# Attention with a mixture of experts on one core: the first copy of the weighted sums moves from behind the second exponential of its pair to between the two

## The diff under test

Position 0 in place of 1 puts the copy of side 0 behind the exponential of unit 0, ahead of that of unit 1. It still waits until TensorE has finished side 0 of the last key block. The copy of side 1 stays behind the exponential of unit 3, and TensorE's order is untouched.

```diff
         TURN_AT = HALF + 5
         OWN_TURN = 5
-        OUT_COPY, OUT_TURN, OUT_SEEN = (1, 3), 13, 11
+        OUT_COPY, OUT_TURN, OUT_SEEN = (0, 3), 13, 11
         SIDE = HQ // 2
```

## The program it belongs to

```python
x = L0_attn_x
xn = _layernorm(x, axis=-1)
x = x + attn(xn, W_kqv) + ffn(xn, ...)          # ffn: 8 experts, 2 per token, and a shared one
# attn
k_, q_, v_ = jnp.split(xn @ W_kqv.T, 3, axis=-1)   # each to (B, H, S, 16)
rel = pos[None, :] - pos[:, None]
bias = alibi_slopes(H)[:, None, None] * rel
score = jnp.einsum('bhsd,bhnd->bhsn', q, k) / scale + bias[None]
attn = jax.nn.softmax(score, axis=-1)
out = jnp.einsum('bhsn,bhnd->bhsd', attn, v)
```

## Baseline

| | |
|---|---|
| median of 3 runs | 2458.93 us (2458.88 to 2464.11) |
| span of the profiled execution | 2465.2 us (this execution took about as long as the slowest of the three, 2464.11 us) |
| TensorE matmuls busy | 2399.8 us, 97% of the span |
| VectorE busy | 1899.4 us, 77% |
| ScalarE busy | 1561.3 us, 63% |
| exponentials, L1379 | 2048, 1109.2 us busy, 1125.9 to 2457.1 us from the start |
| copies of the weighted sums, L1367 | 128, median 379 ns each |
| L1430 in the chain that ended last | 23% of the span |
| L1418 in that chain | 18% |
| L1405 in that chain | 9% |

### Profiler output for the unedited kernel

How to read it: one execution, slowest core, us unless ns; L and a number is a source line. 1 busy time by engine, 2 the same in 40 slices (tenths; PEclk the granted TensorE clock), 3 DMA queues, 4 the chain that set the end, 5 groups by cost and what they waited for, 6 DMA issues and landing times.

```text
span 2465.2 us, 53774 instructions
## 1 busy us (share of the span) xinstructions
PE 2399.8 (97%) x19426; PEld 1490.7 (60%) x19426; DVE 1899.4 (77%) x2889; ACT 1561.3 (63%) x3276; POOL 782.9 (32%) x901
## 2 busy tenths in 40 slices
PE   8999999996999999989999999999999999999998
PEld 7888888886999999963333333333333333333333
DVE  6666566655556555568999999999999999999994
ACT  3333333333343333315888888888888888888888
POOL 2222323225242222210113333333333333333333
PEclk9999999997999999987999999999999999999999
DMA  6999877771332222232425343434344443435321
GB/s 189 185 166 176 172 129 148 140 120 35 87 98 76 76 75 76 77 74 47 84 49 103 62 88 71 87 72 84 74 79 80 74 85 72 87 67 91 64 58 40
DMA packets 177924, 229.05 MB, mean 93 GB/s; under 512 B 42828, under 2 KB 127436, under 8 KB 177656
## 3 DMA queue, kind: packets, MB, share of 16 engines
q1 hardware_dynamic: 153048, 172.02, 37.6%
q0 software_dynamic: 22448, 50.56, 8.6%
q10 hardware_dynamic: 2176, 3.02, 0.3%
HBM read 131.47 MB, written 93.66 MB: 91 GB/s over the span
## 4 chain that ended last, share of the span: by engine, by line
PE 52%; DVE 2%; DMA 1%; ACT 0%; issue 0%; SPq 0%; DVEq 0%; ACTq 0%
PE p_o L1430 23%; PE p L1418 18%; PE p L1405 9%; PE p L1442 1%; DVE part L1255 1%; DMA q_op<-m_row 1%; PE p L1411 1%; ACT probs L1379 0%; SPq L1144 0%; ACT o_sb L1367 0%; DVE neg L1263 0%; DVE att L1282 0%; DVE att L1302 0%; ACT o_t L1357 0%; DVE rec L1279 0%
## 5 line engine op out<-in xcount | busy, mean ns | idle before, releaser
L1255 DVE TENSOR_REDUCE part<-p 128x2 f32<-128x1024 f32 x1024 | 1237.8, 1221 | 79.9 <-PE p L1405 64.8
L1379 ACT ACTIVATE probs<-p 128x512 f32<-128x512 f32 x2048 | 1109.2, 596 | 159.6 <-PE p L1418 122.8
L1405 PE MATMUL p<-k_op,q_op 50*128 50x512 f32 x2048 | 757.2, 461 | 14.0 <-DVE part L1255 10.9
L1418 PE MATMUL p<-q_op,k_op 51*128 51x512 f32 x2048 | 756.5, 451 | 1.9 <-DMA q_op<-m_row 0.7
L1430 PE MATMUL p_o<-probs,v_op 128*32 128x256 f32 x8192 | 657.4, 392 | 5.1 <-ACT o_sb L1367 1.3
L1418 PEld LDWEIGHTS p<-q_op,k_op 51*128 51x128 f32 x2048 | 312.6, 186 | 417.3 <-ACT probs L1379 355.9
L1430 PEld LDWEIGHTS p_o<-probs,v_op 128*32 128x32 f32 x8192 | 163.3, 108 | 359.7 <-ACT probs L1379 285.0
L1405 PEld LDWEIGHTS p<-k_op,q_op 50*128 50x128 f32 x2048 | 307.0, 189 | 29.3 <-DVE part L1255 26.1
L1206 POOL TENSOR_TENSOR att<-o_t,rec 128x256 f32<-128x256 f32 x63 | 39.0, 618 | 809.1 <-DVE rec L1271 809.1
L828 POOL DMA_INDIRECT xe<-xn_scratch,ids x135 | 146.3, 1083 | 340.4 <-DMA ids<-lists_scratch 309.9
L921 ACT ACTIVATE gated_e<-p_gate 128x352 f32<-128x352 f32 x135 | 62.8, 465 | 194.9 <-PE p_gate L859 115.6
(11 more groups left out here) (186 smaller groups left out, 4052.7 us busy)
## 6 DMA issues: line engine op xcount, KB each, us to landing
k_op<-qk_scratch SPq DMA_DIRECT2D x192, 128.0 KB
q_op<-qk_scratch SPq DMA_DIRECT2D x192, 128.0 KB
yr_scratch<-x SPq DMA_DIRECT2D x135, 128.0 KB
qk_scratch<-k_op SPq DMA_DIRECT2D x32, 512.0 KB
qk_scratch<-q_op SPq DMA_DIRECT2D x32, 512.0 KB
v_scratch<-v_op SPq DMA_DIRECT2D x16, 1024.0 KB
v_op<-v_scratch SPq DMA_DIRECT2D x32, 512.0 KB
x<-in_x SPq DMA_DIRECT2D x16, 512.0 KB
```

The costliest lines, as they stand in the source:

```text
L1255: v.tensor_reduce(part[c_ % 2][:, kh, :, qb], p1[use % 2][:], AX.X, ALU.max, negate=True).then_inc(s["s1_read"], 1)
L1379: a.activation(probs[kb % 4][:, h], p2[use % 3][:], ACT.Exp).then_inc(s["s2_read"], 1)
L1405: return t.matmul(p1[use % 2][:, x], q_op[u][lo:lo + S1_ROWS, pair, q0:q0 + P], k_op[u][lo:lo + S1_ROWS, pair, kh * 512:(kh + 1) * 512], s ...
L1418: t.matmul(p2[use % 3][:], k_op[u][lo:lo + S2_ROWS, pair, kb * P:(kb + 1) * P], q_op[u][lo:lo + S2_ROWS, pair, half * HQ:(half + 1) * HQ], ...
```

## On the chip

Slower: a run takes 0.85% more time than it did.

| | before | changed |
|---|---|---|
| median, first comparison (4 runs each) | 2460.05 us | 2482.3 us (2477.77 to 2483.29) |
| ratio, 95% interval | | 1.0085 (1.0068 to 1.0102) |
| ratio, second comparison (20 and 5 runs) | | 1.0064 (1.0040 to 1.0089) |
| span of the profiled execution | 2465.2 us | 2476.0 us |
| first to last exponential | 1331.2 us | 1346.9 us |

The change makes the kernel slower, by 0.64% in one comparison and by 0.85% in the other; the intervals overlap.

The account below looks back on a forecast made before the run. TensorE was taken to bound attention. Each half wins 0.12 us, then loses it again and 0.13 us more; 63 x 0.13 = 8.2 us gives 2467 us, 0.3% slower, range 2459 to 2474 us.

Parts of the forecast that it names:

- TensorE bounds attention, with no slack to win a delay back: Attention: TensorE works almost without a gap, so what delays it once delays the end.
- The wait of the second products for the first copy, now gone, is worth 0.12 us a half: Start of a half: products follow after 1.24 us instead of 1.36, winning at most 0.12 us.
- The first copy starts 0.03 us behind the first products' end, so the third products come 0.13 us late: Start of a half: copy starts about 1796.95, second copy ends 1799.08, products behind unit 5 start 1799.22 instead of 1799.09.
- The third products wait for the second copy, and for nothing else: Behind unit 5: products overwrite what the second copy reads, so they start 0.14 us behind its end.
- The rival that the prediction named: Behind unit 5: turn of maxima holds the products, 0.12 us a half kept, 2451 us; faster by over 0.2% had chance 0.10.
- The delay ends with the third products: Start of a half: the loss counted is 0.13 us at the products behind unit 5, with no later term.

Follow-up runs that it names:

- second comparison: No further edit: the changed kernel run once more against the kernel before; 2483.19 us against 2465.05 us, ratio 1.0064 (1.0040 to 1.0089).

## Looking back

### Why the prediction was wrong

The prediction was 2467 us, 0.3% slower, in a range up to 2474 us; measured were 2482.3 us (0.85% slower than before) and, in a second comparison, 2483.19 us (0.64% slower). The direction was right, the size half of what was measured or less.

The words used here: a half of attention is 32 units, each a score by TensorE and an exponential by ScalarE. The first, second, third and fourth products are TensorE's weighted sums behind units 1, 3, 5 and 7 of a half. The first and second products finish the old half, and ScalarE's first and second copy save them; the third begin the new half. In front of the third stands a turn of maxima, which writes a score buffer.

**The main cause.** The first copy now waits until TensorE has finished the products that it copies, and ScalarE idles 0.26 us there (16.6 us in 64 cases) with the exponential of unit 1 standing behind it. ScalarE has little room at the start of a half, and the loss passes on to TensorE twice: from the second to the third products it takes 1.729 us instead of 1.440, from the third to the fourth 1.331 us instead of 1.237. From the first to the second it takes 1.238 us instead of 1.364. Together that is 0.26 us a half at the fourth products, of which 0.24 us are left at the end of a half, 14.8 us over 61 halves and some 15 us over all 63. From the first to the last exponential it took 1346.9 us instead of 1331.2 us in the first pair of traces, with TensorE equally long at its lower clock level in both.

The end of the exponential of unit 5 sums it up. Against the start of the first products it comes 0.26 us later than before (3.81 us instead of 3.55), and the fourth products start 0.49 us behind it in both kernels: the kernel before had almost nothing to spare there either. The 0.26 us come about so: the exponential of unit 1 starts 0.61 us later behind that of unit 0. Of this 0.26 us come back, as the copy no longer stands behind it, and 0.13 us, as the exponential of unit 4 no longer waits for its score. The exponentials of units 4 and 5 in their turn run 0.06 us slower; smaller differences give back 0.02 us. Two runs show that it is ScalarE's time that matters. When ScalarE was made to do an unused copy of some 0.3 us behind the first copy in the old order, the same two gaps grew (to 1.552 and 1.327 us) and 61 halves took 11.5 us more, though the measured times, with a ratio of 1.0024 (0.9999 to 1.0049), don't set this kernel apart by themselves. When the copies of the changed order were cut to half their width, 61 halves took 1268.0 us, against 1267.3 us before and 1282.1 us with the change.

**TensorE bounds attention, with no slack to win a delay back: right.** Behind the fourth products all gaps of a half stayed as they were within 0.03 us, and of the 0.26 us lost up to there 0.24 us went into the end.

**The wait of the second products for the first copy, now gone, is worth 0.12 us a half: right**, 0.126 us. With this copy between the exponentials of units 0 and 1 they follow the first products after 1.238 us.

**The first copy starts 0.03 us behind the first products' end, so the third products come 0.13 us late: nearly right.** It started 0.06 us behind that end (1800.23 against 1800.17), and the third products came 2.97 us after the first, where 2.94 us was forecast and the kernel before has 2.81. So this term is 0.16 us. For the spacing of two exponentials, 0.49 us was read from the trace. The Trainium skill (ScalarE: Activation LUTs, What ACT_TABLE_LOAD costs) gives 186 ns + 0.833 ns per element for an ACTIVATE with immediate scale and bias, with an overlap of about 93 ns back to back, 0.52 us by an estimate for 512 elements; the traces have 597 ns for one and 0.49 us from one to the next, so one is a little shorter here and they overlap a little more.

**The third products wait for the second copy, and for nothing else: half right.** In the changed kernel they start 0.15 us behind its end, so it does come last there; before, it was 0.33 us. But a second thing has come close. The turn of maxima in front of them writes the score buffer of unit 3 and starts 0.14 us behind the end of that unit's exponential, where before it was 0.39 us. In a kernel with the second copy one exponential earlier, this copy ended 0.84 us before the third products, and still they came later, 1.943 us behind the second: the exponential of unit 3 had ended at 1807.97, 0.14 us before the turn. The rival that the prediction named, that the turn would hide the second copy's delay and the kernel end at 2451 us, fails on both: the turn was late itself, and the copy ended later still.

**The delay ends with the third products: wrong, and this is the failed step.** The sum stopped there with 0.13 us a half. But ScalarE was still behind. The exponential of unit 5 ends at 1803.34; the score of unit 7 needs its buffer, and its weights are loaded 0.05 us later, at 1803.39, which is 0.89 us behind the start of the third products where before it was 0.79. So the fourth products come 1.33 us after the third and not 1.24. This term, 0.09 us a half or 6 us, was left out; the third products' 0.16 us instead of 0.13 add 2 us. An unused copy placed behind the second copy in the old order, so that only the exponentials from unit 4 on come later, showed the left-out term alone: up to the third products nothing moved, and from there to the fourth it took 1.443 us. The Trainium skill (PSUM — Partial Sum Buffer, Engine vs sequencer instructions) says that ScalarE's queue is a strict FIFO; the trace agrees, as the exponential of unit 1 started at 1800.50, behind the copy, though its scores were ready at 1799.60. What stands at the head of this queue is paid by all behind it, and not only by the next that someone waits for.

**What stays open.** The gaps explain some 15 us. The second comparison gave 15.8 us (0.64% of 2465.05), the first 20.9 us (0.85% of 2460.05, from four runs each). The upper end of the second interval takes in 21 us, and single runs of one kernel differ by up to 28 us, so the 5 us between them are not assigned to anything. The forecast was added to 2458.93 us, where 20 later runs of the kernel before have a median of 2465.05 us; with the right terms it would have come to 2474 or 2475 us, still below 2482.3 us.

### What to carry to other kernels

Moving an instruction ahead on an in-order engine gains only what it would have started earlier, and costs the idle time until its input is there, for everything behind it. Before moving it, compare the end of its input with the moment at which the engine would be free for it: here 1796.92 against 1796.63 us (0.49 us behind the start of the exponential in front) in the kernel before. Then follow the delay through every buffer that the engine gives back, until the first idle time that is large enough to take it up, and don't stop at the first waiter.

### What the hardware showed unexpectedly

Two exponentials of each half in the changed kernel, both of the pair behind the second copy, took 652 ns where the median is 597 ns. They started 0.49 us apart as elsewhere, so the pair took 1.14 us instead of 1.09. Unit 5's exponential ends 0.06 us later by that, which is a part of its 0.26 us. With the unused copies in the old order the same pair was slower too (655 and 633 ns for unit 5). What slows them stays open.

TensorE begins attention at the lower level of its clock (granted clock 0.50, 1.2 GHz), and how long it stays there differs between executions: some 17 us behind the first exponential in the first trace of either kernel, some 24 us in a second trace of the kernel before, some 6 us in a second trace of the changed kernel. A change of 0.6% needs more than three runs of each side, or a stretch of the trace that leaves this out.
